# Summing the experts' rows into two tables in place of three

## What was changed

There are two tables instead of three. By the constant, `mamba` zeroes one table and not two, `experts` alternates between two tables, with 4 buffers of result rows (`YO = 2 * TABLES`) in place of 6, and `combine` loads two tables and adds them once. `combine` now has buffers for six blocks (of two tables) in place of four (of three).

```diff
-TABLES = 3
+TABLES = 2
@@ combine
-        IN = 4
+        IN = 6
         ys = sb("ys", [P, IN, TABLES, TB, DM])
...
-        pair_ready = sem("pair_ready")
...
                     dve.wait_ge(ys_in[i % IN], (i // IN + 1) * 16 * TABLES)
-                    dve.tensor_tensor(y[:, 0], y[:, 0], y[:, 1], ALU.add).then_inc(pair_ready, 1)
                     if i >= 2:
                         dve.wait_ge(res_ready, i - 1)
-                    dve.wait_ge(pair_ready, i + 1)
-                    dve.tensor_tensor(sm[:, i % 2], y[:, 0], y[:, 2], ALU.add).then_inc(sum_ready, 1)
+                    dve.tensor_tensor(sm[:, i % 2], y[:, 0], y[:, 1], ALU.add).then_inc(sum_ready, 1)
```

## What the kernel has to compute

```python
x = _layernorm(x + attn(x))                        # state space block
shared = _silu_and_mul(x @ shared_gate_up_w.T) @ shared_down_w.T
shared = shared * sigmoid(x @ sgate_w.T)
routing_weights = softmax(x @ gate_w.T)
topk_w, topk_ids = top_k(routing_weights, 4)
for e in range(16):
    coef = sum(where(topk_ids == e, topk_w, 0.0), axis=-1)
    acc = acc + (_silu_and_mul(x @ w13[e].T) @ w2[e].T) * coef[:, None]
x = _layernorm(x + shared + acc)
```

## The kernel as it stood

| | |
|---|---|
| median of 3 runs | 1300.83 us (1300.23 to 1303.59) |
| the profiled execution | 1301.27 us, span 1299.5 us |
| busy in the span | PE 81%, DVE 63%, ACT 49%, POOL 44% |
| first and last issue of an addition (L1234) | 913.2 and 1236.4 us, 144 in all |
| issue to landing of an addition, min / median / max | 3.5 / 3.8 / 5.6 us |
| first loads of `combine` | issued from 1243.34 us; the chain holds DMA ys<-sums from 1244.20 for 5.59 us |
| zeros (L422) | two writes of 4096 KB, issued at 262.81 and 271.56 us, 16.0 us to landing (median) |
| loads of u that follow (L406) | issued from 272.86 us |

### One profiled run, no edit

How to read it: one execution, slowest core, us unless ns; L and a number is a source line. 1 busy time by engine, 2 the same in 40 slices (tenths; PEclk the granted TensorE clock), 3 DMA queues, 4 the chain that set the end, 5 groups by cost and what they waited for, 6 DMA issues and landing times. The chain is left out here.

```text
span 1299.5 us, 21966 instructions
## 1 busy us (share of the span) xinstructions
PE 1050.3 (81%) x6432; PEld 927.2 (71%) x6432; DVE 814.5 (63%) x2540; ACT 631.6 (49%) x1554; POOL 574.8 (44%) x510
## 2 busy tenths in 40 slices
PE   0599899749989979999979899802999999999900
PEld 0478788637878868788868788702999999999900
DVE  5767777627777667777667765464555555555546
ACT  2345455334455455455445454433555555555513
POOL 1034454113444323444323445353666666666622
PEclk9799999789999999999989999955999999999955
DMA  5000111080111100111100101166677677777585
GB/s 165 0 18 31 45 50 55 26 282 26 46 47 38 50 30 26 52 41 39 50 29 26 42 34 43 46 203 180 105 118 122 118 118 121 120 117 121 87 286 243
DMA packets 80853, 110.37 MB, mean 85 GB/s; under 512 B 10379, under 2 KB 66187, under 8 KB 80523
## 3 DMA queue, kind: packets, MB, share of 16 engines
q0 software_dynamic: 27040, 36.26, 16.5%
q1 hardware_dynamic: 52547, 68.52, 16.4%
q10 hardware_dynamic: 1152, 4.19, 0.8%
HBM read 53.21 MB, written 55.72 MB: 84 GB/s over the span
## 5 line engine op out<-in xcount | busy, mean ns | idle before, releaser
L1234 POOL DMA_INDIRECT sums<-yo,y_row x144 | 223.3, 1551 | 115.3 <-ACT yo L1324 57.5
L486 POOL DMA_INDIRECT x_rows<-x,sloti x128 | 145.6, 1138 | 92.9 <-DVE sloti L977 57.8
L1249 PE MATMUL bank<-we,xT 128*128 x864 | 181.0, 345 | 1.6 <-ACT xT L1304 1.6
L1249 PEld LDWEIGHTS bank<-we,xT 128*128 128x128 f32 x864 | 138.5, 191 | 15.4 <-issue 2.8
L1401 DVE TENSOR_TENSOR hbe<-gse,bank 128x176 f32<-128x176 f32 x144 | 48.7, 338 | 154.4 <-ACT gse L1315 154.4
L1249 PE MATMUL bank<-we,hTe 88*128 x864 | 138.0, 296 | 0.0
L761 ACT COPY hT<-bank 88x256 f32<-88x256 f32 x128 | 47.2, 369 | 185.3 <-PE bank L569 185.3
L577 PE MATMUL bank<-sdn,hT 88*128 88x256 f32 x512 | 132.8, 386 | 0.0
L480 POOL TENSOR_TENSOR y<-y,xD 128x512 f32<-128x512 f32 x28 | 35.6, 1272 | 184.9 <-DVE sloti L977 160.9
L514 PE MATMUL bank<-sup,x1T 128*128 128x352 f32 x512 | 114.9, 347 | 0.0
L1249 PEld LDWEIGHTS bank<-we,hTe 88*128 88x128 f32 x864 | 112.1, 190 | 0.2
(11 more groups left out here) (211 smaller groups left out, 2513.2 us busy)
## 6 DMA issues: line engine op xcount, KB each, us to landing
xr<-x_rows SPq DMA_DIRECT2D x144, 132.5 KB, 2.5
ys<-sums SPq DMA_DIRECT2D x24, 512.0 KB, 10.9
sums<-padrow SPq DMA_DIRECT2D x2, 4096.0 KB, 16.0
raw_e<-in_up SPq DMA_DIRECT2D x16, 352.0 KB
uTb<-in_uT SPq DMA_DIRECT2D x8, 512.0 KB, 4.0
ut<-in_u SPq DMA_DIRECT2D x32, 128.0 KB, 2.2
sums<-acc SPq DMA_DIRECT2D x32, 128.0 KB, 1.7
out_dram<-res_c ACTq DMA_DIRECT2D x8, 512.0 KB, 3.6
```

What stands on the lines that cost most here:

```text
L486: pool.indirect_dma_start(kept.x_rows, bass.IndirectOffsetOnAxis(ap=sloti[:, (c - 1) % 2, j:j + 1].bitcast(U32), axis=0), x1[:, (c - 1) % ...
L1234: pool.indirect_dma_start(kept.sums[t % TABLES], bass.IndirectOffsetOnAxis(ap=y_row[:, r:r + 1].bitcast(U32), axis=0), yo[:, t % YO], None ...
L1249: return pe.matmul(out, x[:, a, j * P:(j + 1) * P], we[0:rows, b, bass.ds(at_col + j * width, width)], **flags)
```

## A guess before measuring

TensorE, busy at full clock, was taken to set the experts' pace, with the zeros' wait on a serial chain. Sum: 1300.8 - 13 (zeros) - 4.3 (combine) + 2 (experts) = 1285.5, about 1286 us; 1280 to 1301 us 8 times in 10.

## Timing with the edit

The edit cost 0.65% of the run time.

The changed kernel takes 1309.01 us (median of 6 runs, 1306.36 to 1315.06) beside 1301.04 us before (6 runs): ratio 1.0065, 95% interval 1.004 to 1.009. It is slower, where 1286 us were forecast.

What follows compares the result with a forecast made beforehand.

Steps and rivals of the forecast that it cites:

- Zeros: In `mamba`, one zero write fewer lands rows of u about 12 us earlier, perhaps 1 us more from TensorE's clock: -13 us.
- Combine: In `combine`, two loads not three for the first block save 1.8 us, two sums on the chain 2.5: -4.3 us.
- the other removed sums: In `combine` from the third block on, sums ran while VectorE waited for ScalarE anyway, so removing them saves nothing.
- The deeper buffers: The deeper buffers were forecast to save nothing.
- Experts: In the experts' additions, two tables allow 2.05 to 2.25 us per tile, just under TensorE's 2.27; loss put at 2 us.
- Late landings: In the experts' additions, landings of 4.7 us and more would be absorbed in part by the four result buffers.
- strongest rival: Additions' loop: landing plus start takes 5.0 us, 2.5 per tile, 33 us lost, about 1317 us; slower by over 0.3%: 0.09.

## Review

### Why the prediction was wrong

**The main cause: two tables let too few additions be under way.** Each addition of 128 rows takes 3.9 us in the median, and 4.0 us in the mean, from issue to landing, and the next one to the same table starts 0.75 us after that. With two tables in turn that is (4.0 + 0.75) / 2 = 2.38 us per tile, more than the 2.26 us in which TensorE makes one; measured were 2.43. The experts' stage grew from 323.2 to 347.1 us from the first to the last addition, +23.9 us. With the additions going over three tables in turn again, the third neither zeroed nor read, and all else as in the changed kernel, it took 323.6 us and the kernel 1287.67 us in place of 1309.01 us.

**Zeros: the mechanism right, the clock wrong, the number in part luck.** It was said that the second batch's rows of u wait behind two 4096 KB writes of zeros, and that dropping one is worth about 13 us, 1 of them as TensorE would stand still too briefly to lose its clock. The stage of the experts started 15.07 us earlier, and with the second write put back 14.5 us later again (912.6 beside 898.1 us); VectorE's wait went 20.1, 7.6 and 20.1 us. About 10 us of it lie in the stretch with the wait: from one store of rows (L414) to the next, 261.47 to 318.71 us before and 257.44 to 304.61 after. That is 2.4 us less than the wait fell by. TensorE did lose its clock: behind a wait of 4.6 us it was granted 0.50 in 277 to 282 us, where it worked throughout, and the same 199 matmuls kept it busy for 38.85 us in that stretch beside 36.35 before. The stretches behind it gained 1.0 us.

The other 4.0 us were gained ahead of the zeros, where the forecast had nothing: 1.0 before the first store of rows, and 3.0 in the stretch just ahead of the zeros (29.8 us between stores before and 26.8 after, and 29.8 again with the write put back). TensorE's mean granted clock in that stretch was 0.77, 0.87 and 0.77, between its levels of 1.2 and 2.4 GHz. The same 3 us appear without a second write: with the experts adding to three tables in turn and still one write of zeros, the last stretch of the second batch took 29.8 us, where the changed kernel took 26.8. What lowered the clock there stays open.

**Combine: right, a little high.** The forecast was -4.3 us, two loads in place of three for the first block and two sums fewer on the chain. Measured were -3.6: the first block's data came 1.56 us sooner (1.8 forecast) and the sums of the first two blocks took 2.07 us off (2.5 forecast), as each later block now takes 5.56 us in place of 5.49. That the other removed sums save nothing held: VectorE's wait for ScalarE grew from 1.01 to 2.21 us. The deeper buffers were not measured alone, but behind the first block VectorE waited for no load, before or after.

**Experts: the step that failed.** The mechanism was named, an addition that may start only when the one two earlier has landed, but it was sized at 2.05 to 2.25 us per tile, "just under TensorE's pace", and a loss of 2 us. Measured were 2.43 us per tile and a loss of 23.9 us. Three things were wrong in that term.

- The lag from landing to start was taken as 0.3 to 0.7 us; it is 0.75 us in 108 of 142 additions. The trace before could not show it directly, as no addition waited for a landing there, but GpSimd started 0.73 us after ScalarE had written the result, in 128 of 144 tiles, and that was the lag to take. With 0.75 us the forecast's own sum gives (3.8 + 0.75) / 2 = 2.28 us, over TensorE's pace and not under it. The upper end, 0.7 us, was the idle time that the profile puts down to a landing, counted from the end of GpSimd's own last instruction. The lower end, 0.3 us, is what GpSimd needs between two additions when nothing has to be waited for.
- The median of the landings was put into the loop. A loop pays the mean. Landings of over 4.3 us were 11 of 144 before, where three tables hid them, and 17 of 144 after.
- Late landings were to be absorbed by the result buffers. Buffers can only absorb what is made up later, and a loop at 2.32 us (3.88 + 0.755, halved) never catches up with a pace of 2.26. GpSimd also issues in order, at least 1.85 us apart, so one late landing holds up the other table's additions too.

An estimate by replay sorts these out: each addition starts at the latest of 1.85 us after the last, 0.755 us after the landing of the one two earlier, and TensorE's pace. Every landing at the median, 3.88 us, gives 331 us; at the mean, 4.0 us, 340 us; the single landings of the trace after, in their order, 345 us, beside 347.1 measured. With what the trace *before* held by itself, its landings and the 0.73 us behind ScalarE, the same replay gives 335 us: some 12 us of the loss could be read ahead. The forecast named as its strongest rival a loop of 2.5 us per tile that loses 33 us. That was the right mechanism at too high a price, and any slower end was given a chance of 0.09.

The Trainium skill, "DMA: Bandwidth & Descriptors", section "Anatomy of one DMA — SWDGE (gpsimd) path", fits a DMA of GpSimd's as 2.0 us and the bytes at 436 GB/s; for 128 KB that is an estimate of 2.3 us. The additions here, indirect and accumulating, take 3.8 to 4.0 us in the median from issue to landing in every kernel measured, so the measurement decides.

**Why not simply drop the wait.** The Trainium skill, "DMA: Bandwidth & Descriptors", section "Two DMAs through the same engine are not ordered", says that the issuing engine has to wait for the first transfer's completion before it issues a second one that depends on it. Two additions to one table can meet in one token's row. No kernel here was run without the wait, so no run shows what would be lost.

### What to carry to other kernels

A table or a buffer that goes round in turn is a loop, and its pace is at best (issue to landing + landing to next start) / number in turn. Here that made 4.81 us with one table (4.84 measured) and 2.38 with two (2.43 measured). Work it out with the mean of the landings and with the start lag that the profile shows for a real wait, and ask for slack over the pace of the engine that sets the time, since a loop at the same pace can't make up a single late landing. Three tables make about 1.55 us, an estimate from the same two figures, beside TensorE's 2.26, and lost nothing here; how little slack would do no run shows. When a tuned kernel has three of something and two would nearly do, the third may be what hides the tail. Where a wait has several candidates, deepening one buffer may only move it to the next engine, as six result buffers did here (ScalarE's wait went from 106.7 to 72.5 us, and VectorE then waited 35.8). The experiment that tells is to give back the one resource under suspicion and leave the others short.

### What the runs showed that was not expected

- GpSimd starts a waiting addition 0.75 us after the landing, with one table as with two, while ScalarE starts 0.1 us after the same event; 1.85 us is the least from one addition to the next with two tables or three, 1.55 of it the instruction itself.
- An addition takes no less time with one table in turn (4.0 us in the median, 3.4 to 6.0, in one run) than with three (3.8 us, 3.7 to 5.0 and, before the change, 3.5 to 5.6): fewer under way did not make them land sooner.
- With two tables the time varies more from run to run (1306.36 to 1315.06 us in 6 runs) than before (1300.23 to 1303.59 in 6, and 1299.07 to 1304.72 in 13 others). That the late landings differ from run to run, and now count, would explain it, but this is argued only.
